# The order of work in every engine's head loop, in a delta-rule attention and expert kernel

### What does this kernel compute?

```python
# attention: H = 16 heads of 128, T = 1024 tokens
q = silu(conv4(x @ q_w)); k = silu(conv4(x @ k_w)); v = silu(conv4(x @ v_w))
gk = -exp(A_log) * softplus(x @ f_w1 @ f_w2 + dt_bias)
beta = sigmoid(x @ b_w)
q = l2norm(q) * Dk ** -0.5; k = l2norm(k)
def step(S, inp):                    # one token
    S = S * exp(g_t)
    err = v_t - k_t @ S
    S = S + b_t * outer(k_t, err)
    return S, q_t @ S
o = scan(step, 0, ...)
o = o * rsqrt(mean(o * o) + eps) * o_norm_w * sigmoid(x @ g_w1 @ g_w2 + g_b2)
x = layernorm(x + o @ o_w)
# then 16 experts, top 2, and a shared one
x = layernorm(x + routed(x) + shared(x))
```

### Which lines change?

In the `for h in range(-1, H)` loop of the transfer queue and of all four engines the calls are put in another order. No function's body and no wait is changed, and no call is added or dropped. The diff in full:

```diff
--- before.py
+++ after.py
@@ -421,15 +421,15 @@
             zero_images()
             for h in range(-1, H):
                 m = h + 2
+                weights(m)
                 send_nb(h)
-                weights(m)
-                send_low(h, F)
                 fetch_nb(h)
                 send_low(h, L)
+                send_low(h, F)
                 fetch_blocks(h)
+                send_solved(h)
                 if h > 1:
                     out_weights(h)
-                send_solved(h)
                 fetch_solved(h)
 
             sp.wait_ge(w_low, H)
@@ -619,39 +619,39 @@
 
             for h in range(-1, H):
                 m, n, o = h + 2, h + 1, h - 2
+                level(0, h, L)
                 pair_blocks(1, h, F)
                 pair_blocks(2, h, F)
+                level(0, h, F)
+                level(1, h, F)
+                softplus_a(n, L)
                 pair_blocks(1, h, L)
-                pair_blocks(3, h, F)
-                pair_blocks(4, h, F)
-                level(0, h, F)
-                pair_blocks(5, h, F)
+                level(1, h, L)
                 pair_blocks(2, h, L)
-                level(0, h, L)
-                level(1, h, F)
-                level(1, h, L)
-                softplus_a(n, L)
+                level(2, h, F)
+                softplus_b(n, L)
+                level(2, h, L)
                 pair_blocks(3, h, L)
                 pair_blocks(4, h, L)
-                softplus_b(n, L)
-                level(2, h, F)
-                level(2, h, L)
+                pair_blocks(5, h, L)
                 level(3, h, F)
                 level(3, h, L)
                 softplus_a(n, F)
-                pair_blocks(5, h, L)
+                pair_blocks(3, h, F)
                 level(4, h, F)
+                softplus_b(n, F)
                 level(4, h, L)
+                inv_rms(o)
+                pair_blocks(4, h, F)
                 level(5, h, L)
-                softplus_b(n, F)
+                level(5, h, F)
+                pair_blocks(5, h, F)
+                q_times_k(n)
+                w_rest(m)
+                level(6, h, L)
                 pair_blocks(6, h, F)
-                q_times_k(n)
-                inv_rms(o)
-                level(5, h, F)
                 pair_blocks(6, h, L)
-                w_rest(m)
                 level(6, h, F)
-                level(6, h, L)
                 init(n, L)
                 columns(n)
                 init(n, F)
@@ -863,56 +863,56 @@
 
             for h in range(-1, H):
                 n, p, o = h + 1, h - 1, h - 2
-                keep_tail(n, QF)
+                f_start(n, L)
+                f_e(n, L)
+                take_first(h)
+                scale_ow(p)
                 copy_x(4, p, L)
-                f_start(n, L)
-                take_first(h)
-                f_e(n, L)
                 keep_tail(n, KL)
                 tap(n, KL)
+                keep_tail(n, QF)
+                tap(n, QF)
+                square_o(o)
                 copy_x(4, p, F)
                 f_l(n, L)
+                silu(n, KL)
                 copy_x(5, p, L)
-                tap(n, QF)
-                scale_ow(p)
-                square_o(o)
-                silu(n, KL)
                 tap(n, KF)
                 silu(n, QF)
+                f_start(n, F)
                 squares(n, KL)
+                f_e(n, F)
+                copy_x(6, p, L)
+                init_kr(n, L)
                 f_d(n, L)
                 if n == 0:
                     betas()
-                copy_x(6, p, L)
-                f_start(n, F)
-                f_e(n, F)
+                copy_x(5, p, F)
                 copy_u(p, 0)
-                copy_x(5, p, F)
-                f_l(n, F)
                 keep_tail(n, VL)
                 tap(n, VL)
+                f_l(n, F)
                 silu(n, KF)
+                tap(n, VF)
                 copy_u(p, 1)
-                tap(n, VF)
                 copy_x(6, p, F)
-                init_kr(n, L)
                 raise_blocks(h)
                 copy_u(p, 2)
                 f_d(n, F)
                 copy_u(p, 3)
                 squares(n, QF)
                 copy_u(p, 4)
+                silu(n, VL)
                 lower_t(h)
                 copy_u(p, 5)
-                silu(n, VL)
+                init_kr(n, F)
                 squares(n, KF)
                 copy_u(p, 6)
-                init_kr(n, F)
-                copy_krt(h, F)
+                copy_krt(h, L)
                 silu(n, VF)
                 gate(n)
                 copy_u(p, 7)
-                copy_krt(h, L)
+                copy_krt(h, F)
 
             square_o(H - 2)
             e_top(0)
@@ -1267,78 +1267,78 @@
 
             for h in range(-1, H):
                 m, n, p, o = h + 2, h + 1, h - 1, h - 2
+                take_qk(0, h)
                 take_kk(0, h, F)
-                take_qk(0, h)
+                w_top(m)
                 add_t(4, p, L)
                 f_low(n, L)
-                copy_tt(4, p, L)
                 conv(n, KL, (1,))
-                take_qk(1, h)
                 take_kk(1, h, F)
                 conv(n, KL, (2,))
+                copy_tt(4, p, L)
+                take_qk(1, h)
+                take_kk(1, h, L)
                 conv(n, KL, (3,))
-                take_kk(1, h, L)
+                add_t(4, p, F)
                 conv(n, QF, (1,))
-                take_qk(2, h)
+                take_kk(2, h, F)
                 conv(n, QF, (2,))
                 conv(n, QF, (3,))
+                take_qk(2, h)
+                conv(n, KF, (1,))
                 add_t(5, p, L)
-                add_t(4, p, F)
-                take_kk(2, h, F)
+                copy_tt(4, p, F)
+                gated(o)
                 copy_tt(5, p, L)
-                conv(n, KF, (1,))
+                take_qk(3, h)
                 take_kk(2, h, L)
-                copy_tt(4, p, F)
                 conv(n, KF, (2,))
-                gated(o)
+                take_kk(3, h, F)
+                conv(n, KF, (3,))
                 copy_tt(6, p, L)
-                take_kk(3, h, F)
-                take_qk(3, h)
-                conv(n, KF, (3,))
                 take_kk(3, h, L)
-                w_top(m)
                 f_low(n, F)
+                add_t(5, p, F)
+                conv(n, VL, (1,))
                 add_s(p, 0)
-                conv(n, VL, (1,))
-                add_t(5, p, F)
+                take_qk(4, h)
+                take_kk(4, h, L)
                 add_r(p, 1)
+                copy_tt(5, p, F)
                 conv(n, VL, (2,))
-                copy_tt(5, p, F)
+                take_kk(4, h, F)
                 conv(n, VL, (3,))
-                take_qk(4, h)
-                take_kk(4, h, F)
-                take_kk(4, h, L)
+                conv(n, VF, (1,))
                 add_s(p, 1)
-                conv(n, VF, (1,))
                 conv(n, VF, (2,))
                 copy_tt(6, p, F)
                 add_r(p, 2)
-                take_kk(5, h, L)
                 mean_square(o)
                 solve_small(h)
                 add_s(p, 2)
                 take_kk(5, h, F)
-                take_qk(5, h)
+                take_kk(5, h, L)
                 add_r(p, 3)
                 solve_pairs(h, 4)
+                take_qk(5, h)
                 add_s(p, 3)
                 add_out(o, 0)
                 add_r(p, 4)
                 solve_pairs(h, 8)
                 add_s(p, 4)
                 solve_end(h)
-                take_kk(6, h, F)
                 add_r(p, 5)
                 conv(n, VF, (3,))
+                take_kk(6, h, F)
+                take_kk(6, h, L)
+                add_s(p, 5)
                 take_qk(6, h)
-                add_s(p, 5)
-                take_kk(6, h, L)
                 add_r(p, 6)
                 add_out(o, 1)
                 sums(n)
                 add_s(p, 6)
+                add_r(p, 7)
                 init_at(n)
-                add_r(p, 7)
                 init_r(n, L)
                 init_r(n, F)
             gated(H - 2)
@@ -1775,66 +1775,66 @@
 
             for h in range(-1, H):
                 n, p, o = h + 1, h - 1, h - 2
+                proj_f(n, L)
                 level(0, h, L)
+                x_(4, p, L)
+                proj(n, KL)
                 proj_qtail(n)
-                x_(4, p, L)
-                proj_f(n, L)
                 level(0, h, F)
-                proj(n, KL)
                 t_(4, p, L)
+                proj(n, QF)
+                if n == 0:
+                    betas()
                 level(1, h, F)
                 x_(4, p, F)
                 tt_(4, p, L)
                 level(1, h, L)
-                proj(n, QF)
-                if n == 0:
-                    betas()
+                proj_f(n, F)
+                t_(4, p, F)
+                level(2, h, F)
                 x_(5, p, L)
-                level(2, h, F)
-                t_(4, p, F)
```

(31 more changed lines are left out.)

### What did one profiled run look like?

One profiled execution on the slowest core, in us unless ns is written; L12 is line 12 of the kernel. 1 busy time (PEld: TensorE's weight loads), 2 busy tenths in 40 slices (PEclk: granted clock), 3 DMA queues, 4 the chain that ended last, 5 costly groups with the idle time before them and its releaser, 6 DMA issues.

```text
span 1130.4 us, 20443 instructions; the slowest of 8 cores (1092.0 to 1130.4 us)
## 1 busy us (share of the span) xinstructions
PE 977.9 (87%) x6572; PEld 880.7 (78%) x6572; DVE 792.3 (70%) x1916; ACT 599.6 (53%) x1336; POOL 727.1 (64%) x997
## 2 busy tenths in 40 slices
PE   6586888879698989898999898989898979787995
PEld 4476778768598979897989788979897968665884
DVE  6466675939396868786878677868686864523898
ACT  3865555647374747574757565747574741111331
POOL 4388566767477777777777867777877775212241
PEclk8687889989798989998999999989998998766998
DMA  5033314150413141313141313231412020410110
GB/s 154 1 38 49 27 40 33 32 57 23 57 31 63 26 63 25 63 26 60 29 63 26 55 34 63 26 63 26 65 25 48 22 48 22 159 42 1 53 33 20
DMA packets 128746, 50.52 MB, mean 45 GB/s; under 512 B 69760, under 2 KB 124032, under 8 KB 128640
## 3 DMA queue, kind: packets, MB, share of 16 engines
q1 hardware_dynamic: 128640, 49.20, 24.8%
HBM read 37.06 MB, written 12.12 MB: 44 GB/s over the span
## 4 chain that ended last, share of the span: by engine, by line
PE 56%; DVE 14%; POOL 10%; DMA 8%; issue 7%; ACT 3%; SPq 0%; POOLq 0%; DVEq 0%; ACTq 0%
PE a L1490 15%; PE ch L1490 9%; PE lvL L1490 7%; PE tiF L1490 7%; DMA TT<-scr_TT 7%; PE tiL L1490 6%; PE lvF L1490 6%; PE a L1583 2%; POOL sinv L518 2%; POOL PB L553 2%; POOL NTK L602 1%; PE tiF L1660 1%; DVE acc L1235 1%; POOL FF L605 1%; DMA scr_T<-bT 1%
## 5 line engine op out<-in xcount | busy, mean ns | idle before, releaser
L602 POOL TENSOR_TENSOR NTK<-NTK,PB 128x256 f32<-128x256 f32 x192 | 126.5, 659 | 103.2 <-issue 68.3
L1007 DVE SCALAR_TENSOR_TENSOR pre<-a,const,pre 128x511 f32<-128x511 f32 (+2 forms) x240 | 177.6, 740 | 10.2 <-ACT pre L715 9.5
L1490 PE MATMUL lvF<-FF,NTK 128*128 128x128 f32 x896 | 131.9, 293 | 4.5 <-POOL FF L605 4.4
L1490 PEld LDWEIGHTS lvF<-FF,NTK 128*128 128x128 f32 x896 | 120.2, 205 | 8.4 <-POOL FF L605 6.4
L1490 PE MATMUL lvL<-FL,NTK 128*128 128x64 f32 x896 | 118.6, 276 | 7.9 <-DVE NTK L1074 4.2
L1490 PEld LDWEIGHTS lvL<-FL,NTK 128*128 128x128 f32 x896 | 111.7, 196 | 10.8 <-POOL FL L605 9.7
L605 POOL TENSOR_TENSOR FF<-FF,PB 128x512 f32<-128x512 f32 x96 | 108.0, 1125 | 0.0
L834 ACT COPY U<-ch 128x128 f32<-128x128 f32 x128 | 34.1, 266 | 126.3 <-PE ch L1490 123.2
L499 POOL TENSOR_TENSOR fsp<-fsp 128x512 f32<-128x512 f32 x32 | 40.8, 1275 | 75.2 <-DVE fsp L1017 75.2
L1490 PE MATMUL a<-xh,whh 128*128 128x512 f32 (+1 forms) x192 | 80.4, 419 | 7.8 <-DVE R L1045 3.1
L1490 PE MATMUL ch<-R,TT 128*128 128x128 f32 x256 | 64.2, 337 | 17.2 <-DVE R L1191 16.4
(11 more groups left out here) (329 smaller groups left out, 2915.6 us busy)
## 6 DMA issues: line engine op xcount, KB each, us to landing
wh<-in_heads SPq DMA_DIRECT2D x16, 512.0 KB
scr_A<-NTK SPq DMA_DIRECT2D x32, 256.0 KB, 2.3
TM<-scr_T SPq DMA_DIRECT2D x16, 512.0 KB, 4.1
TT<-scr_TT SPq DMA_DIRECT2D x16, 512.0 KB
fsp<-in_experts SPq DMA_DIRECT2D x6, 384.0 KB, 3.4
ow<-in_o_w SPq DMA_DIRECT2D x16, 128.0 KB
wh<-in_experts SPq DMA_DIRECT2D x3, 384.0 KB, 3.1
R<-in_xT SPq DMA_DIRECT2D x2, 512.0 KB, 6.5
```

The source lines that it names most:

```text
L602: nc.gpsimd.tensor_tensor(kl, kl, bcast(pl[:, :, 1:2], [P, C * HALF // n, n]), ALU.mult)
L1007: nc.vector.scalar_tensor_tensor(dst[:, back:], src[:, 0:TH - back], w, dst[:, back:], ALU.mult, ALU.add).then_inc(conv_done if end else c ...
L1490: return nc.tensor.matmul(o, l, r, start=start, stop=stop)
```

### What were the times without the change?

| | before |
|---|---|
| time, median of 3 | 1142.17 us (1136.21 to 1167.53) |
| profiled execution, its own time | 1132.07 us |
| its span, slowest core (core 1) | 1130.4 us |
| spans of all cores | 1092.0 to 1130.4 us |
| busy: PE / PEld / DVE / ACT / POOL | 977.9 / 880.7 / 792.3 / 599.6 / 727.1 us |
| one head, GpSimd's power (L518) to the next | 583.25 to 638.27 us |
| granted TensorE clock, core 1 | 0.900 |
| chain that ended last | PE 56%, DVE 14%, POOL 10%, DMA 8%, issue 7%, ACT 3% |

### What did the forecast say?

The prediction took the kernel as bound by TensorE fed in fixed order through 16 heads, with small scan steps at each head's end; 0.9 - 0.3 + 0.6 + 0.2 = 1.4 us per head, 21 us over 15, gave 1121 us (1092 to 1152).

### What happened to the run time?

The kernel now needs 2.8% less time.

| | before | after |
|---|---|---|
| time, median | 1141.94 us (4 runs) | 1107.60 us (4 runs, 1106.25 to 1108.55) |
| ratio | 1 | 0.9715, 95% interval 0.9676 to 0.9753 |
| profiled execution, its own time | 1132.07 us | 1108.52 us |
| its span, slowest core | 1130.4 us | 1106.8 us (core 2) |
| start to the first power (L518), mean of 8 cores | 54.3 us | 60.5 us |

What follows compares the result with a forecast made beforehand.

Steps and rivals of the forecast that it cites:

- 1.4 us per head over 15 heads: Whole kernel: 0.9 - 0.3 + 0.6 + 0.2 us saved per head, 21 us over 15 heads.
- 1121 us: Whole kernel: the forecast time, with a range of 1092 to 1152 us.
- Less idle time in the scan's slots, 0.9 us less and 0.3 us back: TensorE's scan: products moved before s(2) and y(5) save 0.9 us idle per head; newly adjacent products cost 0.3 us.
- 0.2 us of clock: TensorE after its gaps: shorter gaps give back some 0.2 us per head of some 1.8 us lost to low clock.
- Silu ahead of the solved blocks, the next head 0.6 us earlier: ScalarE: silu and table load no longer stand before the squares GpSimd's power needs; next head starts some 0.6 us earlier.
- The way to the other side: Strongest way to a slower kernel: later scan and early rounding; 1.5 us per head would give 1165 us.
- The scan starts later and runs into the head's end: TensorE's scan: low-value projection now precedes its first product, a level product its first state, pushing it into the head's end.
- The rounding holds VectorE until the transfer lands: VectorE: the weights' earlier rounding waits for their transfer; with the later scan, 1.5 us per head would give 1165 us.

### Why was the prediction right, and where its terms were off?

**The outcome and its main causes.** The time fell from 1141.9 to 1107.6 us (0.9715). Two parts of the change gain and one loses. The main gain is the new order in the lists of the four engines: with the transfers' order and the weights' rounding at their old places the changed kernel reaches 0.9691 (0.9592 to 0.9789), and an undisturbed head takes 52.7 us instead of 55.0, with 2.04 us of TensorE idle instead of 3.28. Over 15 heads that is some 35 us. The transfers' order put alone into the kernel before gives 0.9844 (1115.4 us), and within the changed kernel it gives the same, 0.9538 / 0.9691 = 0.9842. The rounding of the weights at the head's start takes part of it back: with it alone put back, the changed kernel took 1076.6 us (0.9538), so it costs 0.9715 / 0.9538 = 1.0186, about 21 us (the kernel before took 1141.9 us beside the one and 1131.6 beside the other, so the times themselves are not compared; by the intervals the factor is some 1.01 to 1.03). The parts multiply to 0.9717. Which moves within the engines' lists save the 2.3 us per head was tested for one slot only, before the fifth step's state product; for the others it stays open.

**"1.4 us per head over 15 heads" and 1121 us.** An undisturbed head went from 55.0 to 53.9 us, 1.1 us, or 16 us over 15 heads; all heads together lost 26.5 us in the mean of eight cores (847.5 to 821.0), and the start took 6 us longer. The direction was right, and the time lies inside the range, but two terms of 1.5 to 2% with opposite signs were not in the sum (the transfers' order and the early rounding), and the engines' lists saved 2.3 us per undisturbed head, not 1.4. That these errors left the time so near is in part luck.

**Less idle time in the scan's slots, 0.9 us less and 0.3 us back.** Near in size, in part by luck: idle time of a head fell from 3.28 to 2.63 us, 0.65 against 0.6, but with the rounding put back it is 2.04 us, so the new order itself took off 1.2. The gaps of 0.84 and 0.88 us are gone, and 0.35 and 0.46 us stand where dependent products became neighbours. Half of the reason was wrong. The slot before the third step's state product is not better filled: a level product of some 0.84 us took the place of an output product of 1.03. What changed is the state update that TensorE waits for. VectorE's update of the third step began 1.68 us after the start of TensorE's product s(2) (625.56 and 623.88 us), and it begins 0.85 us after it now (778.53 and 777.68). It stands directly behind the solve of the small blocks in both kernels. Of the 0.83 us, 0.48 are one small copy of that solve, which took 0.65 us beside a GpSimd product (`q_times_k`, which the change moves behind both halves of level 5) and takes 0.17 now; the other 0.35 are that the solve starts 0.73 us ahead of s(2) instead of 0.38. In heads at a clock of 1.00 the scan begins 30.2 us after the power instead of 28.2, and the solve 39.7 instead of 39.9. No run moved this part alone, so the share of each is read from the trace. With the last slot alone moved, in the kernel before, idle time did not fall at all (listed waits 3.41 us against 3.26), for 0.64 us of wait moved to a convolution step; that kernel took 1127.7 us, ratio 0.9974 with an interval that holds 1.

**0.2 us of clock.** This term was mis-sized too. The prediction put the loss behind low clock at 1.8 us per head and 0.2 of it as recovered. In the kernel before, heads in which the granted clock fell (mean 0.96 to 0.97 over the head) took 55.0 us and heads of the same order of work at 1.00 took 54.4, so the clock was worth 0.6 us in all. In the changed kernel undisturbed heads stay at 1.00. With only the last slot put back the wait of 0.96 us returned, the clock fell to 0.97, and a head took 54.8 us: 0.2 us more idle and 0.7 us more busy time of the same instructions. A gap of this size does not bring the clock down each time: in the kernel before the wait of 0.88 us also stands in the heads that stay at 1.00. The Trainium skill, TensorE: Matmul & The Clock Gate, section "What's actually happening", says that the array's clock is gated by how busy it has been and has two states, 1.2 and 2.4 GHz. By that the slot's filling counts twice, once for the idle time and once for the clock; the heads at 54.8 and 53.9 us agree.

**Silu ahead of the solved blocks, the next head 0.6 us earlier.** GpSimd's wait before its power did fall, from 3.40 to 0.81 us. But no time can be credited for it: in undisturbed heads of the kernel before TensorE waited no more than 0.23 us for GpSimd in the first 20 us after the power, so the chain through the power did not hold it, and no run shows any of the 0.6 us. The move was not run by itself.

**The way to the other side.** It had two halves. "The scan starts later and runs into the head's end" was right in its first half (30.2 us after the power instead of 28.2) and wrong in its second: from the first to the last of its eight u products it took 27.8 us before and 25.2 now, and ends 0.5 us sooner in the head. "The rounding holds VectorE until the transfer lands" was right, and it has a second part that was not foreseen: in 81 of 128 cases the copy takes 1.6 to 2.0 us instead of 0.68, most often 2.00, beside a GpSimd product that began ahead of it. 2.00 - 0.68 = 1.32 us of VectorE's time, and a head became 1.2 us shorter with the copy put back to its old place, where it takes 0.68 us. The Trainium skill, SBUF — State Buffer, section "SBUF: two separate sides", says that VectorE in a two-port mode and GpSimd lock one port pair against each other for a whole instruction. The trace agrees: the copy ended at 750.13 us, 0.55 us behind the end of the GpSimd product at 749.58, and so did each of the 81, 0.55 to 0.56 us behind such an end. The cost at the start is the other half: the second copy waited 7.1 to 8.7 us for its transfer on every core, and not at all with the copy at its old place, where the first power comes 7 us sooner (53.4 instead of 60.5 us).

**The transfers.** The prediction put no gain on the moved fetch, only a risk that VectorE waits for it. With the transfers' whole order changed alone the kernel took 1115.4 us (0.9844). Exchanging just two lines, so that the 512 KB of weights are issued ahead of the column transfer, gave 0.9924 (0.9891 to 0.9957), and 0.9932 when the fetch also waited for its old time. In the trace a 4 KB packet then takes 187 to 406 ns in the mean of a core, and 640 to 776 ns behind the column transfer, whose 1,024 elements are 4 bytes each. Why a packet is slowed by what stands in front of it was not isolated. That the waits for the solved blocks are shorter as well (5.5 instead of 12.7 us per core) is measured; that the faster packets of the other cores are the reason is only argued.

### What carries over to other kernels?

When a loop of in-order lists is rebuilt, price each moved call at its new place: a copy of 0.68 us can take 2.00 us beside another engine's work, and a fetch can be slow or fast by what it is queued behind. A gap of under 1 us on TensorE can cost more in clock than in idle time (0.7 against 0.2 us here); compare heads of one trace at both clocks before sizing it. Put parts back one at a time, since the fastest kernel here, 1076.6 us, was the change without one of its moves, and an order among engines works as a set: TensorE's old list among the changed ones took 1241.7 us.

### What did the runs show of the hardware?

- The column transfer in front of the weights goes with some three times the time of a 4 KB packet: 640 to 776 ns in the kernel before, 187 to 300 ns with the two lines exchanged.
- VectorE's 128 x 1024 copy took 0.68 us at one place and 2.00 us at another that overlaps a GpSimd product; it ended 0.55 to 0.56 us after that product in all 81 cases. A 64 x 8 copy of 0.17 us took 0.65 us in the same way in the kernel before, and ended 0.02 to 0.03 us after the GpSimd instruction in 111 of 128 cases.
- The same head at the same order of work took 54.4 or 55.0 us on different cores and in different heads of one execution, by whether the granted clock fell at the turn to the next head (1.00 or 0.96 to 0.97 in the mean).
